# Graph layers kernel: the dense output product is scaled from PSUM by VectorE, without ScalarE's copy

### What does this kernel compute?

```python
h = jnp.maximum(_layernorm(x, axis=-1), 0.0)
x = x + _L3_gnn_ref(h, edge_index, ...)
# inside, where a node has only its own loop, the softmax weight is 1:
out = (h @ W).reshape(N, HEADS, D_MODEL).mean(axis=1) + bias
mu = out.mean(axis=-1, keepdims=True)
var = ((out - mu) ** 2).mean(axis=-1, keepdims=True)
ln = ln_gamma * (out - mu) * jax.lax.rsqrt(var + LN_EPS) + ln_beta
return jax.nn.relu(ln) + x
```

### What was edited?

ScalarE no longer copies the second half of `Q` to `O`. VectorE's scaling reads it from PSUM and writes `O`; it now waits for the store that last used that `O` buffer. TensorE starts the next product in `Q` once this scaling is done (`d_o`), where it had waited for the copy (`d_qe`). In stages 0 and 2 the reciprocal and the scaling move to the place in VectorE's slot that they already had in stages 1 and 3, ahead of the aggregates.

```diff
@@ scale5, VectorE
             o = O[s6 % 2]
             dve.wait_ge(d_r5, d6 + 1)
+            at_least(dve, d_ost[s6 % 2], (d6 // 2) * 16)
             for g in range(G):
-                last = dve.scalar_tensor_tensor(o[:, g, :], o[:, g, :], SM["r5"][:, s6, g:g + 1],
+                last = dve.scalar_tensor_tensor(o[:, g, :], Q[:, g, F:2 * F], SM["r5"][:, s6, g:g + 1],
                                                 be3b[:, :], ALU.mult, ALU.add)
             last.then_inc(d_o, 1)
@@ dense_dve_first
-        if shared(ph) and ok6:
+        if ok6:
             rstd5()
...
-        if shared(ph) and ok6:
+        if ok6:
             scale5()
...
-        if not shared(ph) and ok6:
-            rstd5()
...
-        if not shared(ph) and ok6:
-            scale5()
@@ dense_act_rest, ScalarE
             last.then_inc(d_sq, 1)
-            at_least(act, d_ost[s5 % 2], ((d5 // 2) if isinstance(d5, int) else q5 * 2 + s5 // 2) * 16)
-            act.activation(O[s5 % 2][:, :, :], Q[:, :, F:2 * F], ACT.Copy).then_inc(d_qe, 1)
@@ dense_pe_q, TensorE
             te.wait_ge(d_ut, d5 + 1)
-            at_least(te, d_qe, d5)
+            at_least(te, d_o, d5)
             bias_rows(te, Q)
```

More of the change, by code:

```diff
@@ L416, in program @@
     d_ld = [lasting(f"dense_x_loaded{i}") for i in range(4)]
-    (d_bn, d_sq, d_qe, d_agx, d_agu, d_ag3, d_nm1, d_u, d_s2, d_sd2, d_r2, d_t, d_xb, d_x3,
+    (d_bn, d_sq, d_agx, d_agu, d_ag3, d_nm1, d_u, d_s2, d_sd2, d_r2, d_t, d_xb, d_x3,
      d_nm3, d_u3, d_sg, d_pt, d_ut, d_q, d_r3, d_xh, d_sd5, d_r5, d_o, d_out) = (lasting(f"dense_{n}") for n in
-        ("stats", "q_squares", "q_evacuated", "x_moments", "u_moments", "x3_moments",
+        ("stats", "q_squares", "x_moments", "u_moments", "x3_moments",
          "neg_mean1", "u", "var2", "std2", "rstd2", "t", "xb", "x3", "neg_mean3", "u3", "std3", "transposed",
```

### Where does the old version spend its time?

One profiled execution on the slowest core, in us unless ns is written; L12 is line 12 of the kernel. 1 busy time (PEld: TensorE's weight loads), 2 busy tenths in 40 slices (PEclk: granted clock), 3 DMA queues, 4 the chain that ended last, 5 costly groups with the idle time before them and its releaser, 6 DMA issues. The chain is left out here.

```text
span 4074.3 us, 48161 instructions
## 1 busy us (share of the span) xinstructions
PE 2843.5 (70%) x8712; PEld 1346.9 (33%) x8712; DVE 3092.8 (76%) x11838; ACT 2272.0 (56%) x6945; POOL 2532.5 (62%) x2318
## 2 busy tenths in 40 slices
PE   1656561553798983666677776888888599469997
PEld 1222220211343431333344443444444333134443
DVE  3444435665699996999999998999999633479997
ACT  0222220211687871999888885777777655223333
POOL 1777760666555650666677774777777577247786
PEclk7888885555899996889777777999999799789998
DMA  2999982876444542777644453555555255379997
GB/s 77 270 270 278 276 258 97 193 186 162 130 136 131 146 133 76 211 214 214 200 143 145 148 149 107 164 162 159 156 163 164 89 161 160 104 242 324 330 322 228
DMA packets 742417, 741.12 MB, mean 182 GB/s; under 512 B 98065, under 2 KB 530610, under 8 KB 742116
## 3 DMA queue, kind: packets, MB, share of 16 engines
q1 hardware_dynamic: 698212, 650.88, 53.3%
q0 software_dynamic: 43904, 87.17, 8.9%
HBM read 486.78 MB, written 254.11 MB: 182 GB/s over the span
## 5 line engine op out<-in xcount | busy, mean ns | idle before, releaser
L712 PE MATMUL Q<-WW,U3T 128*128 128x256 f32 x1568 | 490.9, 467 | 0.0
L778 POOL DMA_INDIRECT ARENA<-T,IDX x392 | 391.2, 998 | 125.7 <-issue 106.0
L609 POOL TENSOR_TENSOR X<-X,be2b 128x512 f32<-128x512 f32 x196 | 235.2, 1200 | 297.9 <-ACT UU L679 211.1
L712 PEld LDWEIGHTS Q<-WW,U3T 128*128 128x128 f32 x1568 | 341.7, 229 | 152.4 <-issue 100.6
L892 DVE TENSOR_TENSOR X<-X,c0b 128x512 f32<-128x512 f32 x196 | 136.1, 695 | 304.3 <-DMA X<-in_x_dram 302.7
L646 ACT ACTIVATE U<-X,SMnm,SMr 128x128 f32<-128x128 f32 x784 | 321.1, 482 | 63.2 <-DVE SMnm L534 63.2
L1544 POOL DMA_INDIRECT T<-ARENA,ENDN x196 | 197.9, 1010 | 217.8 <-DVE ARENA L1486 163.6
L987 PE MATMUL BK<-ARENA,CC 128*128 128x512 f32 x392 | 243.2, 705 | 78.4 <-ACT ARENA L927 78.4
L906 DVE BATCH_NORM_STATS2 STS<-ARENA 128x6 f32<-128x128 f32 x784 | 169.3, 278 | 167.5 <-DMA ARENA<-T,IDX 167.5
L1717 PE MATMUL BK<-ARENA,W2T 128*128 128x512 f32 x392 | 223.9, 678 | 102.0 <-DVE ARENA L1835 102.0
L778 POOL DMA_INDIRECT ARENA<-in_x_dram,SRC x196 | 203.8, 1040 | 145.0 <-POOLq L98 77.4
(11 more groups left out here) (268 smaller groups left out, 7979.3 us busy)
## 6 DMA issues: line engine op xcount, KB each, us to landing
ARENA<-AL SPq DMA_DIRECT2D x296, 256.0 KB
T<-X SPq DMA_DIRECT2D x196, 258.0 KB, 3.7
ARENA<-T SPq DMA_DIRECT2D x196, 258.0 KB, 3.3
X<-T SPq DMA_DIRECT2D x196, 258.0 KB, 3.9
T<-X SPq DMA_DIRECT2D x196, 256.0 KB, 3.4
X<-in_x_dram SPq DMA_DIRECT2D x195, 256.0 KB, 5.9
out_dram<-O SPq DMA_DIRECT2D x195, 256.0 KB, 3.1
T<-ARENA SPq DMA_DIRECT2D x98, 258.0 KB
```

The lines of the kernel that those rows point to most:

```text
L609: pool.tensor_tensor(x, x, be2b[:, :].unsqueeze(1).broadcast_to([P, G, F]), ALU.add).then_inc(d_xb, 1)
L712: last = te.matmul(Q[:, g, :], U3T[s5 % 2][:, g * P:(g + 1) * P], WW3[:, :], start=False, stop=g % 2 == 1)
L778: pool.indirect_dma_start(out=SR[b][:, g, :], out_offset=None, in_=source, in_offset=bass.IndirectOffsetOnAxis(ap=index[:, c * G + g:c * G ...
```

### What were the times without the change?

| | |
|---|---|
| median of 3 runs | 4067.49 us (4047.59 to 4070.12) |
| the profiled execution's own time, and its span | 4076.11 us, 4074.3 us |
| VectorE busy | 3092.8 us, 76% |
| TensorE busy | 2843.5 us, 70% |
| GpSimd busy | 2532.5 us, 62% |
| ScalarE busy | 2272.0 us, 56% |
| L691, ScalarE's copy of Q | 196 times, 578 ns median |
| L501, VectorE's scaling | 784 times, 346 ns median |

### What was predicted before the run?

VectorE was taken to hold stages 0, 1 and 3, leaving a gain only in stage 2: 4067 - 17 (stage 2) + 6 (stage 1), about 4057 us, 8 times in 10 between 4025 and 4090.

### Faster or slower?

The kernel now needs 1.8% less time.

The median fell from 4065.06 us (6 runs) to 3990.72 us (3982.78 to 4007.72, 6 runs): the ratio is 0.9824, with a 95% interval of 0.9802 to 0.9846. That is 74 us, where about 10 had been forecast.

What follows compares the result with a forecast made beforehand.

Steps and rivals of the forecast that it cites:

- the overlap: Stage 0: VectorE's last scaling, 2.97 us beside GpSimd's adds, otherwise 1.1; the move shifts it perhaps 0.4 us, nothing on balance.
- the forecast's opening statement: All stages: work leaving ScalarE can shorten the time only in stage 2; VectorE holds stages 0, 1 and 3.
- a shorter wait for ScalarE's root: Stage 2: the removed 0.58 us copy stood just ahead of the root for which VectorE's reciprocal waited 1.09 us.
- a new ring: Stage 2: scaling 1.1 us, Q product 4.8, squares and roots 1.6, reciprocal, statistics and waits 1.2: 8.7 us per chunk.
- a floor of 8.3: Stage 2: VectorE's own work keeps each chunk from falling below about 8.3 us.
- The start: Stage 2: about 8.9 us per chunk in the kernel before the change.
- the 0.35 us: Stage 2: gain taken for each of 49 chunks, 17 us in all.
- a Q that comes late: Stage 1: in the quarter of chunks at the low clock VectorE waits some 0.5 us, 6 us lost.
- Stage 3: Stage 3: scaling ends before Q starts even now, so no change.
- Reading PSUM costs VectorE nothing: VectorE's scaling: reading PSUM costs nothing to speak of, 678 against 675 ns for a 128x512 add.

### Why was the prediction wrong?

The forecast was 4057 us, 4025 to 4090, most likely no clear change. The measured 3990.72 us lies below the range.

**Main cause, and the step that failed.** The forecast said of stage 0, projection of edge layer 1: "moving the work ahead of it shifts the overlap by perhaps 0.4 us either way, nothing on balance". The overlap was seen (VectorE's four residual scalings took 2.97 us beside GpSimd's adds instead of 1.14) but treated as a fixed tax that could only slide. It is close to all or nothing: four scalings that start with GpSimd's first add lose 1.83 us, one of them to the end of the first add and one to the end of the second, and four that start 2 us ahead of it lose nothing. The change moved them out of the overlap in every chunk: the scalings fell from 2.42 to 1.14 us per chunk and stage 0 from 10.55 to 9.26, 61 us of the 85 that the four stages gained. With GpSimd's adds cut to 8 of 128 columns in that stage, the kernel before gained 63 us (ratio 0.9838), stage 0 falling from 10.55 to 9.28 us per chunk, while the changed kernel's stage 0 gained only 9 us. So some 44 to 51 us of the 74 are the overlap itself. The 10 to 17 us of stage 0's 61 that remain were not isolated.

A page of the Trainium skill bears on this: "SBUF — State Buffer", section "Who interferes with whom", says that a VectorE instruction with two inputs in SBUF contends with a GpSimd instruction that reads SBUF, and that the contention for the pair of ports is an exclusive lock. The trace agrees: a VectorE add of 128x4 elements, 0.15 us alone, took 1.18 us when it started 0.03 us after a GpSimd add of 1.19 us, and ended 0.02 us after it, while the GpSimd add kept its length.

**Which part of the change removes the overlap.** The new order alone all but does: the scalings took 1.18 us per chunk and the kernel 4024.42 us (4075.31 before). The copy gone alone takes the scalings to 1.37 us per chunk but the kernel only to 4057.04: GpSimd's adds there meet another VectorE instruction with two inputs in SBUF, a small add that costs 13 us in stage 0, and 11 us of long scalings remain. So the forecast's opening statement, that what leaves ScalarE can shorten the time only in stage 2, failed too: without the copy stage 0 fell from 10.55 to 9.95 us per chunk. Neither part gives the whole: together they give 74 us, alone 51 and 18. The order without the missing copy leaves chunks of 10 to 11 us in stage 0. The exact link from each part to the new distance between scaling and add was read from timelines, not isolated.

**Stage 2, projection of layer 2.** The forecast had 17 us, from a shorter wait for ScalarE's root, a new ring of 8.7 us per chunk (scaling, Q product, squares and root, reciprocal, and the scaling again) and a floor of 8.3 by VectorE's work. It measured 27 us (9.12 to 8.55 us per chunk). Place and direction were right. The ring was mis-sized: TensorE waited for the scaling only 6.2 us in 390, so it was seldom the limit. VectorE was busy 371.50 of 390 us, which is 8.1 us per chunk, and its wait for the root fell by half, from 26.5 us in 400 to 13.5 in 390. The 8.7 us were worked out with TensorE at its low level (1.2 GHz) all through, while the granted clock of the stage is a mix of both levels, 0.72 of full speed on the mean before and 0.79 after. The start was off as well, 9.12 us per chunk and not 8.9; and the 0.35 us that the forecast took per chunk is neither the 0.2 that its ring leaves nor the 0.6 that its floor leaves. Stage 2 of the two kernels, then TensorE's wait on the changed one:

```profile
2040.00:2460.00 420.00, 318.09 (x924) 187.97 (x923) 384.87 (x2112) 365.22 (x1242) 304.72 (x276) 0.72 0.50 145
...
1980.00:2370.00 390.00, 287.06 (x913) 165.32 (x912) 371.50 (x2099) 342.55 (x1188) 301.80 (x275) 0.79 0.51 154
...
PE Q L698 <- DVE O L502: 6.2, 11, 0.9
```

The gain needs both parts: with the order alone stage 2 takes 9.05 us per chunk and with the copy gone alone 9.15, neither clear of the spread between traces (9.02 to 9.18 for unchanged code), and in the latter TensorE waits 69.5 us in 410 for the late scaling.

**Stage 1, aggregation.** VectorE was full, 360.00 of 360 us, so the copy could give nothing. In the quarter of chunks at the low clock VectorE was to wait 0.5 us for a Q that comes late, 6 us in all. Measured: 5 us lost (8.08 to 8.19 us per chunk). The size held, the mechanism only in part. TensorE now waits for VectorE's scaling, 109.4 us in 340, and ScalarE sometimes for Q, but of this only 2.7 us in 340 reach VectorE, in 6 waits for ScalarE's root. That is about half of the loss; the rest lies in VectorE's own busy time, for a reason that stays open, and the match of the total is partly luck. These are the changed kernel's waits:

```profile
PE Q L698 <- DVE O L502: 109.4, 42, 3.8
...
ACT Q L685 <- PE Q L707: 16.9, 21, 1.3
ACT UU L654 <- DVE SMnm L525: 14.1, 26, 0.7
...
DVE SMr L490 <- ACT SMsd L689: 2.7, 6, 0.5
```

**Stage 3.** No change was forecast, 14.14 to 14.10 us per chunk measured.

**Reading PSUM costs VectorE nothing.** It held. The scaling as a group in stage 1, first of the kernel before, then of the one after (times | busy us, mean ns | idle before):

```profile
L501 DVE SCALAR_TENSOR_TENSOR O<-O,SMr,be3b 128x128 f32<-128x128 f32 x183 | 51.9, 345 | 0.0
```

```profile
L502 DVE SCALAR_TENSOR_TENSOR O<-Q,SMr,be3b 128x128 f32<-128x128 f32 x168 | 47.0, 343 | 0.0
```

**Range.** It was drawn around the sum of small terms, and its one large uncertainty, the overlap of 1.8 us in each of 49 chunks of stage 0 (up to 90 us), was given 0.4 us a chunk. The trace before prices the overlap: 111.07 us of residual scaling for 47 chunks of stage 0, against 47 x 1.14 = 54 without it, so 57 us. A range that let it vanish whole would have reached 4000 us, and the 10 us more that stage 2 gave lead from there to the 3990 measured.

### What carries over to other kernels?

When an instruction in the trace takes two or three times as long as the same instruction elsewhere, find what the other engines ran beside it, as waiting can be counted as busy time, before pricing a change of order: such a term can vanish whole or double, and it can outweigh what the change is about. In a software-pipelined loop such an overlap can last over tens of chunks, so that the mean hides two speeds, here 9.3 and 11.2 us per chunk. A change that moves it away can also move it onto another instruction: look at every VectorE instruction with two inputs in SBUF that the GpSimd work can meet. And a cause read from two traces is best tested by keeping the alignment and shrinking the work that it collides with; holding that work back puts a new wait on the path.

### What did the runs show of the hardware that was not expected?

- VectorE instructions with two inputs in SBUF waited for the end of the GpSimd add that was running, and passed between two adds. Of four residual scalings, 128x128 float32, 347 ns each alone, the first took 1173 ns beside the first add (1.19 us) and the second 1346 ns beside the second (1.31 us). Beside adds of 0.25 us the four took 1.23 us, and 1.14 alone.
- The size of the waiting instruction did not matter: an add of 128x4 elements, 0.15 us alone, took up to 1.18 us and ended 0.02 us after the GpSimd add.
- Batch statistics, with one input in SBUF, kept their 0.86 us for four beside such adds in stage 1.
- The overlap persisted: in the kernel before it held from 1141 to 1320 us without a break, let go for six chunks, and held again from 1390 us to past 1500. Why a chunk falls into it or out of it was not isolated.
